# Softmax sums streamed over GpSimd's pair sums, with both query halves in one attend

### Which function is being tuned?

```python
q, k, v = (to_heads(q), to_heads(k), to_heads(v))          # (B * 8, 1024, 32)
attn = jax.nn.softmax(jnp.einsum('bnd,bmd->bnm', q, k) / jnp.sqrt(jnp.float32(hd)), axis=-1)
attn_out = jnp.einsum('bnm,bmd->bnd', attn, v)
...
out = alpha * attn_out + (1.0 - alpha) * v_diff            # v_diff: v diffused over the grid
out = jnp.einsum('bchw,oc->bohw', out, proj_w) + proj_b[None, :, None, None]
```

### Which lines change?

Before, an attend served one unit: two heads' values and two heads' ones in the four 32-column tiles of TensorE, with one PSUM bank to each query half. After:

- `unit_of` alternates the halves (u % 2), and one attend serves a round of two units: two heads' values for both query halves in the four column tiles, all in bank 4.
- The ones go to bank 5. GpSimd adds the probabilities of the second round of a group of four units onto those of the first (`sum_probs`), and one set of four ones matmuls runs over the result (`attend_sums`). The last group of an image is not added, and has two sets.
- The query/key projections and the group means leave the attend banks for bank 3, which they share with the scores of the second head: they wait until its exponential has read it, and the next score of that head waits until they are drained.
- VectorE's reciprocals of the sums, in four pieces a half, become a Ln while ScalarE drains the sums and an Exp with scale -1.
- The row tiles go two to each odd unit in units 0 to 7, one on each side of the attend, and none in the even units there; before they had four uneven lists.
- The last attend of an image follows the first value projection of the next, and the output projection follows the diffusion.
- The exponentials of a group's second round go to their own buffer, `prob_odd`; the low part of the mix shares `v_diffused`'s place; the sum over the images (`feat_d`) is waited for only before the next use.

```diff
-SECOND_QUAD_AT = dict(zip((0, 2, 4, 7), QK))
-FIRST_QUAD_AT = dict(zip((2 * UNITS + 2, 2 * UNITS + 4, 2 * UNITS + 6, 2 * UNITS + 10), QK))
-DRAIN_AT = {NT + 1: 0, 1: 1}
-RECIP_AT = {UNITS + 10: (0, 0), 2 * UNITS + 2: (0, 1), 3 * UNITS + 10: (1, 0)}
+SECOND_QUAD_AT = dict(zip((3, 5, 7, 9), QK))
+FIRST_QUAD_AT = dict(zip((2 * UNITS + 3, 2 * UNITS + 5, 2 * UNITS + 7, 2 * UNITS + 9), QK))
+DRAIN_AT = {UNITS * (pair + 1) + 1: pair for pair in range(PAIRS - 1)}
+DRAIN_SUMS_AT = {UNITS * (pair + 1) + 3: pair for pair in range(PAIRS - 1)}
...
-ROW_TILES = ((2, 1, 0, 2, 1, 1, 2, 1, 1, 1, 0, 1, 1, 2, 0, 0),
-             (0, 1, 1, 2, 1, 1, 2, 1, 1, 1, 0, 2, 2, 1, 0, 0),
-             (0, 0, 2, 2, 1, 1, 1, 2, 1, 0, 0, 2, 2, 2, 0, 0),
-             (0, 0, 2, 2, 2, 2, 1, 2, 1, 0, 0, 2, 1, 1, 0, 0))
+ROW_TILES = ((0, 2, 0, 2, 0, 2, 0, 2, 1, 1, 1, 2, 1, 2, 0, 0),) * PAIRS
...
+        K = Uses(sem("quad_ready"), sem("quad_free"), bank[3], ["means"] + [(quad, *j) for quad in range(2) for j in QK])
...
+            def sum_probs(b, group, half):
+                pair, u = group // 4, 4 * (group % 4) + 2 + half
+                for ab in range(2):
+                    T[ab].wait_drained(pool, b, ("score", pair, u))
+                pool.wait_ge(prob_used, FREE + b * ROUNDS + 2 * group + 1)
+                even = prob_at(pair, u - 2)
+                pool.tensor_tensor(even, even, prob_at(pair, u), ALU.add).then_inc(prob_summed, 1)
...
-            def attend(b, pair, u, ahead):
...
-                for i in range(2):
+            def attend(b, n):
+                pair, t = divmod(n, NT)
...
+                for half in range(2):
                     for ab in range(2):
                         h = 2 * pair + ab
-                        col = (ab + 2 * ((pair + i) % 2)) * HD
-                        last = pe.matmul(O[half][col:col + HD, :], ones[:, 0:HD] if i else v[:, t, h * HD:(h + 1) * HD],
-                                         prob[:, u % 4, ab, :], start=t == 0, stop=t == NT - 1, tile_position=(0, col))
+                        col = (2 * half + ab) * HD
+                        last = pe.matmul(O[0][col:col + HD, :], v[:, t, h * HD:(h + 1) * HD],
+                                         prob_at(pair, 2 * t + half)[:, ab, :], start=t == 0, stop=t == NT - 1,
+                                         tile_position=(0, col))
                 last.then_inc(prob_used, 1)
+
+            def attend_ones(b, pair, u, first, final):
+                for half in range(2):
+                    for ab in range(2):
+                        col = (2 * half + ab) * HD
+                        last = pe.matmul(O[1][col:col + HD, :], ones[:, 0:HD], prob_at(pair, u + half)[:, ab, :],
+                                         start=first, stop=final, tile_position=(0, col))
+                last.then_inc(sums_used, 1)
...
+                if group < GROUPS - 1:
+                    pe.wait_ge(prob_summed, FREE + b * ADDS + 2 * group + 2)
+                    attend_ones(b, pair, 4 * m, m == 0, m == 3)
...
-            def scores(b, pair, u):
+            def scores(b, pair, u, quad_used):
...
+                    if ab and quad_used is not None:
+                        K.wait_drained(pe, *quad_used)
...
-                    if u % 2 and n > 1:
-                        for last in (n - 2, n - 1):
-                            attend(b, *divmod(last, UNITS), ahead)
...
+                    if n % 2 and n >= 3:
+                        attend(b, (n - 3) // 2)
+                    if n % 4 == 3 and n >= 7:
+                        attend_sums(b, (n - 7) // 4)
...
                     if n in SECOND_QUAD_AT:
-                        if n == 0:
-                            pe.wait_ge(attended_out, FREE + 2 * b * HALVES)
+                        T[1].wait_drained(pe, b, ("score", pair, u))
                         project_qk(b, 1, *SECOND_QUAD_AT[n])
...
+            def drain_sums(b, pair):
+                act.wait_ge(sums_used, FREE + b * SUMS + (pair + 1) * 4 + (pair == PAIRS - 1))
+                to = slice(2 * HD * (pair % 2), 2 * HD * (pair % 2 + 1))
+                for half in range(2):
+                    act.activation(den[to, half * HALF:(half + 1) * HALF], O[1][2 * HD * half:2 * HD * (half + 1), :], ACT.Ln)\
+                        .then_inc(sums_out, 1)
+
+            def invert_sums(b, quad):
+                act.wait_ge(sums_out, FREE + 2 * (b * PAIRS + 2 * quad + 2))
+                act.activation(den[:, :], den[:, :], ACT.Exp, scale=-1.0).then_inc(inverted, 1)
...
-                act.wait_ge(prob_used, FREE + b * ALL_UNITS + max(pair * UNITS + u - 3, 0))
+                group = 4 * pair + u // 4
+                if u % 4 < 2:
+                    act.wait_ge(sums_used, FREE + b * SUMS + max(group - 1, 0))
+                elif group:
+                    act.wait_ge(prob_used, FREE + b * ROUNDS + 2 * group)
+                    act.wait_ge(prob_summed, FREE + b * ADDS + 2 * group - 1 + u % 2)
...
-                for piece in range(RECIPS):
-                    invert_sums(b - 1, 1, 1, piece)
```

More of the change, by code:

```diff
@@ L48 @@
 QK = ((0, 0), (0, 1), (1, 0), (1, 1))
-SECOND_QUAD_AT = dict(zip((0, 2, 4, 7), QK))
-FIRST_QUAD_AT = dict(zip((2 * UNITS + 2, 2 * UNITS + 4, 2 * UNITS + 6, 2 * UNITS + 10), QK))
-DRAIN_AT = {NT + 1: 0, 1: 1}
-RECIP_AT = {UNITS + 10: (0, 0), 2 * UNITS + 2: (0, 1), 3 * UNITS + 10: (1, 0)}
[L53 to L57, removed]
+SECOND_QUAD_AT = dict(zip((3, 5, 7, 9), QK))
+FIRST_QUAD_AT = dict(zip((2 * UNITS + 3, 2 * UNITS + 5, 2 * UNITS + 7, 2 * UNITS + 9), QK))
+DRAIN_AT = {UNITS * (pair + 1) + 1: pair for pair in range(PAIRS - 1)}
+DRAIN_SUMS_AT = {UNITS * (pair + 1) + 3: pair for pair in range(PAIRS - 1)}
+MIX_AT = {2 * UNITS + 5: (0, 0), 2 * UNITS + 7: (0, 1)}
+MIX_HI_AT = {2 * UNITS + 8: (0, 0), 2 * UNITS + 10: (0, 1)}
+MIX_LO_AT = {2 * UNITS + 9: (0, 0), 2 * UNITS + 11: (0, 1)}
+ROUNDS = PAIRS * NT
+GROUPS = ROUNDS // 2
+SUMS = GROUPS + 1
+ADDS = 2 * (GROUPS - 1)
 UNFOLD_ROWS_AT = {0: 0, UNITS: 1}
@@ L294, in attention_phase @@
         unfold = sb("unfolded_y", [P, 2, H, HW])
-        vd = sb("v_diffused", [P, CT, N])
+        vd, vd_at = sb_at("v_diffused", [P, CT, N])
+        fl = over("mix_lo", [P, CT, N], F32R, vd_at)
         mx = sb("row_max", [P, 2, NT, 2])
@@ L301, in attention_phase @@
         vf = [over(f"v_folded_{part}", [P, 4, FT, C], F32R, room_at + k * 8192) for k, part in enumerate(("hi", "lo"))]
-        prob = over("prob", [P, 4, 2, HALF], F32, room_at)
+        prob_even = over("prob_even", [P, 4, 2, HALF], F32, room_at)
         att = over("attended", [P, N], F32, room_at + 16384)
@@ L500, in attention_phase @@
         prob_used = sem("prob_used")
+        sums_used = sem("sums_used")
+        prob_summed = sem("prob_summed")
         attended_out = sem("attended_out")
+        sums_out = sem("sums_out")
         scaled_made = sem("scaled_made")
@@ L529, in unit_of, with prob_at, quad_used_at @@
         def unit_of(u):
[L530 to L537, removed]
+            return u % 2, u // 2
+        def prob_at(pair, u):
+            group = 4 * pair + u // 4
+            return prob_even[:, 2 * (group % 2) + u % 2] if u % 4 < 2 else prob_odd[:, u % 2]
+        def quad_used_at(b, n):
+            if n in SECOND_QUAD_AT:
+                return b, (1, *SECOND_QUAD_AT[n])
+            if n in FIRST_QUAD_AT:
+                return b + 1, (0, *FIRST_QUAD_AT[n])
+            return (b + 1, "means") if n == MEANS_AT else None
         def next_pair(b, pair):
@@ L693, in unfold_columns @@
                 pool.wait_ge(pool_unfold, b * 4 + 2 * c + 2)
-                if c == 0:
-                    pool.wait_ge(mixl_made, FREE + b * 4)
+                if c == 0 and not (isinstance(b, int) and b == 0):
+                    for m in range(CT):
+                        Q[m].wait_ready(pool, b - 1, ("proj", 1))
                 to = vd[:, c, :].rearrange("p (y x) -> p y x", y=H)
@@ L716, in sum_normed @@
                 Q[1].wait_drained(pool, b, ("spread", 1))
+                pool.wait_ge(feat_added, FREE_DMA + b * 16)
                 pool.sem_inc(feat_asked, 1)
                 pool.dma_start(feat_d, xw[:, :, 4:4 + N], accum_op=ALU.add).then_inc(feat_added, 16)
-                pool.wait_ge(feat_added, (b + 1) * 16)
-                pool.sem_inc(feat_done, 1)
+            def sum_probs(b, group, half):
[5 more added lines that the diff above has]
+                pool.tensor_tensor(even, even, prob_at(pair, u), ALU.add).then_inc(prob_summed, 1)
             def turn(b, post, ahead):
                 for n in range(ALL_UNITS):
+                    group, half = divmod(n - 4, 4)
+                    if group >= 0 and half < 2:
+                        sum_probs(b, group, half)
                     if n in UNFOLD_ROWS_AT:
@@ L748, in turn @@
                     sum_normed(b - 1)
-            for s in [u.free for u in M + T + Q + K] + [mixl_made, prob_used, mix_made, rowmax_made,
```

(150 more changed lines are left out.)

65 lines of the change are left out of this document (26 added, 39 removed).

### Where does the old version spend its time?

The page is one execution under the profiler, slowest core; times in us unless marked ns, Lnnn a source line. Parts: engine busy times, 40 slices in busy tenths (PEclk is TensorE's granted clock), DMA queues, the critical chain, the costliest instruction groups (busy, mean ns, idle before and its releaser), DMA issues. The chain is left out here.

```text
span 3151.9 us, 43262 instructions
## 1 busy us (share of the span) xinstructions
PE 2940.3 (93%) x15220; PEld 1949.0 (62%) x15220; DVE 1838.8 (58%) x3276; ACT 1581.6 (50%) x2876; POOL 476.4 (15%) x334
## 2 busy tenths in 40 slices
PE   4899999999999999999999997789999999999998
PEld 3434555555555555455455554568888888888887
DVE  3564565565565565565565553246666666666666
ACT  1444554554554554554554453335555555555554
POOL 3121222222222222222222102400000000000000
PEclk9998999999999999999999998869999999999999
DMA  3112114114114114113113113110000000000000
GB/s 104 34 21 68 21 21 108 21 21 108 21 21 108 21 21 108 21 25 105 21 25 91 21 21 94 67 42 21 34 7 33 13 33 33 7 33 18 28 20 13
DMA packets 40202, 130.63 MB, mean 41 GB/s; under 512 B 6728, under 2 KB 16080, under 8 KB 34768
## 3 DMA queue, kind: packets, MB, share of 16 engines
q1 hardware_dynamic: 35808, 112.59, 13.2%
q0 software_dynamic: 4208, 15.73, 1.9%
HBM read 43.89 MB, written 33.55 MB: 25 GB/s over the span
## 5 line engine op out<-in xcount | busy, mean ns | idle before, releaser
L1311 DVE TENSOR_REDUCE row_max<-bank 128x1 f32<-128x512 f32 x1024 | 658.3, 685 | 493.5 <-PE bank L837 492.3
L1130 ACT ACTIVATE prob<-bank 128x512 f32<-128x512 f32 x1024 | 557.2, 597 | 436.3 <-PE bank L888 433.4
L867 PE MATMUL bank<-prob,v 128*32 128x512 f32 x2048 | 512.9, 623 | 0.0
L867 PE MATMUL bank<-prob,ones 128*32 128x512 f32 x2048 | 512.2, 623 | 0.0
L837 PE MATMUL bank<-stack 96*128 96x512 f32 x1024 | 418.4, 462 | 73.7 <-DVE row_max L1311 29.7
L888 PE MATMUL bank<-stack 98*128 98x512 f32 x1024 | 398.5, 460 | 16.6 <-ACT prob L1130 11.5
L837 PEld LDWEIGHTS bank<-stack 96*128 96x128 f32 x1024 | 177.0, 191 | 352.4 <-DVE row_max L1311 167.1
L1770 ACT ACTIVATE z<-z,norm_shift,norm_scale 128x512 f32<-128x512 f32 x256 | 199.2, 778 | 259.1 <-DVE h_lo L1814 259.1
L1759 ACT ACTIVATE z<-z,norm_shift,norm_scale 128x512 f32<-128x512 f32 x256 | 198.9, 777 | 224.7 <-DVE h_lo L1801 166.0
L1801 DVE TENSOR_TENSOR h_lo<-z,h_hi 128x512 fp32r<-128x512 f32 x256 | 176.7, 690 | 225.6 <-ACT h_hi L1761 225.5
L888 PEld LDWEIGHTS bank<-stack 98*128 98x128 f32 x1024 | 186.6, 193 | 114.2 <-ACT prob L1130 54.4
(11 more groups left out here) (198 smaller groups left out, 4871.1 us busy)
## 6 DMA issues: line engine op xcount, KB each, us to landing
stack<-qk_parts SPq DMA_DIRECT2D x192, 256.0 KB, 4.9
xin<-x SPq DMA_DIRECT2D x8, 1024.0 KB, 5.7
x<-x SPq DMA_DIRECT2D x8, 1024.0 KB, 4.9
tokens_after_attention<-x SPq DMA_DIRECT2D x8, 1024.0 KB, 3.9
tokens_normed<-xn_padded SPq DMA_DIRECT2D x8, 1024.0 KB, 8.1
x_normed<-tokens_normed SPq DMA_DIRECT2D x8, 1024.0 KB, 4.8
tokens<-tokens_after_attention SPq DMA_DIRECT2D x8, 1024.0 KB, 4.8
out<-tokens POOLq DMA_DIRECT2D x16, 512.0 KB, 3.2
```

Source lines behind the costliest of these rows:

```text
L867: last = pe.matmul(O[half][col:col + HD, :], ones[:, 0:HD] if i else v[:, t, h * HD:(h + 1) * HD], prob[:, u % 4, ab, :], start=t == 0, st ...
L1130: act.activation(prob[:, u % 4, ab, :], T[ab].tile[:, :], ACT.Exp, scale=HEAD_SCALE)\
L1311: dve.tensor_reduce(mx[:, h % 2, t, half:half + 1], M[half].tile[:, :], AXX, ALU.max)\
```

### How fast was the old version?

| | before |
|---|---|
| median of 3 runs | 3156.84 us |
| profiled execution, its own time | 3153.49 us |
| its span | 3151.9 us |
| TensorE busy (matmul) | 2940.3 us, 93% |
| VectorE busy | 1838.8 us, 58% |
| ScalarE busy | 1581.6 us, 50% |
| GpSimd busy | 476.4 us, 15% |
| attends (L867), first and last start | 104.1 and 1928.7 us |

### Did it help?

The kernel now needs 3.5% more time.

The changed kernel took 3267.19 us (median of 4 runs, 3263.76 to 3271.5) against 3155.9 us before (4 runs, 3154.4 to 3157.4). The ratio is 1.0353, 95% interval 1.0335 to 1.0371: 3.5% slower, 111 us.

A forecast was written before the change was run, and what follows sets the result against it. Attention was taken as bound by TensorE's in-order stream, busy 286.5 of 300 us. The sum 3157 - 103 - 20 + 15 + 50 gave 3099 us; it predicted 3097 us, 8 times in 10 between 3045 and 3145.

The forecast's parts named there:

- The shared bank: Score bank 3, also holding query/key projections: second-head scores wait for drains, 62 waits at 0.8 us, 50 us lost.
- The saved stream: Ones matmuls in TensorE's attends: four units need 0.86 us less, in 120 groups, 103 us off the time.
- GpSimd's sums: 240 GpSimd additions of 128x1024 at 2.38 us, 571 us, said to fit on average; 15 us charged for late sums.
- Relief of VectorE and a covered last attend: VectorE loses its reciprocals and an image's last attend no longer waits alone: 20 us less, an estimate.
- slow case: Full 1.6 us bank waits (100 us) and GpSimd holding up exponentials (another 35 us): 3170 us; slower had chance 0.15.

### Why was the prediction wrong?

The prediction was 3097 us, in a range of 3045 to 3145 us, and the kernel took 3267 us, 111 us more than the kernel before. Two things failed. The largest single cost, 77 us for the new order of the row tiles, has no term in the sum. And what the shorter stream of TensorE saves was taken off the time in full, with TensorE's other waits and its clock left as they were.

**The main cause: the new list of row tiles puts the first tiles of a pair ahead of their data.** The change fills unit 1 of each pair with two row tiles, one of them before the unit's scores. In pairs 1 to 3 these tiles read stacks that can be refilled only when the pair before has left them. In the stretch looked at, the last exponential of that pair ended at 1199.78 us, the third DMA for the first stack landed at 1205.96 us, and TensorE, whose instructions stand in program order, waited for it from 1202.79 to 1206.00 us. It stood so 24 times, 81.8 us in all against 10.2 us before. With only these two tiles moved from unit 1 to unit 2 the kernel took 3190 us, 77 us less, and that wait fell to 11.3 us. The prediction does not mention the new list: it put it at nothing without a reason and never asked when each tile's stack lands. The old lists have nothing in units 0 and 1 of pairs 2 and 3 and only a tile behind the attend in unit 1 of pair 1, which hints at the deadline.

**The shared bank: about right.** The prediction charged 50 us for scores that wait until a projection has been drained from the score bank (62 waits of 0.8 us). The trace has 53 waits of 1.1 us, 57.8 us. With seven of the eight projections of an image in another bank the kernel took 3232 us, 35 us less. The net cost is less than the wait, since 12.5 us came back as waits on row maxima. Both edits together gave 3154 us, so these two causes are as large as the 111 us between the kernels, while the forecast saving is missing.

**The saved stream: the work was right, the time was not.** The prediction took off 103 us for 120 sets of ones matmuls at 0.86 us (the block that it read has steps of 0.45, 0.43 and 0.43 us, so the size is fair). Putting the ones matmuls back in every round, without GpSimd's sums, on the kernel with the later tiles cost 72 us (3190 to 3261 us). That is what the saving is worth in this order of work. The table shows where the rest went; "at clock 0.50" is TensorE's busy time inside those stretches of the trace in which the granted clock is 0.50.

| profiled execution, us | span | TensorE busy | of it at clock 0.50 | not busy |
|---|---|---|---|---|
| before | 3151.9 | 2940.3 | 164.5 | 211.6 |
| after | 3269.9 | 2903.9 | 320.5 | 366.0 |
| after, two tiles later | 3197.9 | 2888.4 | 268.2 | 309.5 |
| the same, ones in every round | 3258.9 | 2970.9 | 231.6 | 288.0 |
| after, two tiles later, projections in another bank | 3149.6 | 2869.6 | 240.8 | 280.0 |
| after, old tile lists, projections in another bank | 3137.9 | 2879.8 | 252.8 | 258.1 |

An attend takes 1.94 us at the lower clock and 1.06 us at the full one, so half of the time at clock 0.50 is an estimate of what the lower clock costs. By it the ones matmuls in every round add 101 us of work at full clock (2970.9 - 115.8 against 2888.4 - 134.1 us), as forecast, but TensorE is then at the lower clock less (18 us of cost) and idle 21.5 us less, part of it in shorter waits for VectorE and ScalarE. These two executions lie 61 us apart, the medians 71 us. Between the kernels before and after the same estimate gives 114 us less work at full clock, 78 us more for the lower clock and 154 us more idle: 118 us more, the difference of the spans. The attends themselves are busy only 59 us less (515.9 to 456.7 us).

**Relief of VectorE and a covered last attend: not seen.** The prediction took off 20 us for them. VectorE lost its reciprocals and is busy 100 us less (1838.8 to 1738.5 us), but it was already idle for 42% of the span before the change, and TensorE's waits on row maxima stayed (29.7 and 28.0 us). Neither part was tried alone.

**GpSimd's sums: over-charged.** The prediction charged 15 us and built its slow case on them, with GpSimd 60% busy; it is 49% busy (146 of 300 us, 1000 to 1300 us). With 8 of 512 columns added, and all waits kept, the kernel took 3274 us: no difference. GpSimd waits 654 us ahead of its sums for TensorE; it has time to spare. The Trainium skill, "SBUF — State Buffer", section "Summary: rules for kernel authors", says that of a VectorE instruction with two SBUF inputs and a GpSimd operation that reads SBUF, the second to issue waits until the first is done. No run here tests it: of VectorE's 48 instructions on `attended`, `v_diffused` and `mix_lo` with two SBUF inputs, none overlaps a GpSimd addition in the trace after.

**The clock was left out.** The sum used durations at full clock throughout. The granted clock was 0.969 over the span before and 0.944 after, and by the estimate above the lower clock costs 78 us more than before. Around a wait of 3.2 us it fell to 0.50 and came back about 6 us after work resumed, so an attend in that stretch took 1.94 us in place of 1.06 us. Behind 23 of the 24 waits on a stack the clock is at 0.50, from within the wait or from at most 1.3 us after it. The Trainium skill, "TensorE: Matmul & The Clock Gate", section "What's actually happening", has it that the clock is gated by how busy the engine has been, at 1.2 or 2.4 GHz; the trace agrees, its clock is 0.50 or 1.00 of full speed and nothing else. The 77 us of the two tiles hold some of this: with them moved, TensorE is idle 56.5 us less and busy 15.5 us less with the same instructions.

**What stays open.** From before to after the runs give 3156 - 72 (saved stream) + 77 (first tiles) + 35 (bank) + 21 (rest of the new tile list) = 3217 us, if the costs add as the first two did and the 72 us hold in each kernel. The 21 us are what the four old lists of row tiles gave back in place of the new one. The other 50 us or so are not pinned down by a run. Their place is known in part: in the kernel with the old lists and the other bank TensorE is still idle 46.5 us more than before, with waits on row maxima (44.8 us, 29.7 before), on the stacks (23.1, 10.2 before) and on `v_folded_lo` between two images (12.9 us, not in the list of before), and the granted clock is 0.954. An attend for each round in place of a block of two units is a further candidate. None was tried alone.

### What carries over to other kernels?

When a schedule moves work earlier on an engine that runs in program order, look up for each moved item when its inputs are ready, the DMAs first: two tiles one unit too early cost 77 us here, more than the 72 us that leaving out 120 of 256 sets of ones matmuls brought. A wait behind a shared buffer can be priced from its drain chain, but what it costs in the end can be less: 58 us of waits cost 35 us. Work taken from the busiest engine may come back as waits for the others and as a lower clock (101 us of work, 72 us of time); try the reverse edit to see what it is worth.

### What was not expected of the hardware?

- A wait of 3.21 us on TensorE was followed by about 6 us at a granted clock of 0.50, after work had resumed. The fall began within the wait (0.82 in its last microsecond). The same clock stands behind 23 of the 24 waits of this kind, of 1.8 to 4.4 us.
- 240 GpSimd additions of 128x1024 (566 us) beside VectorE and ScalarE cost no time that the runs can tell: VectorE's row maxima took 686 ns with them and 685 ns before, and cutting the additions to 8 columns left the time unchanged.
- Two waits on different causes added up when removed (77 + 35 against 113 us, each within some 14 us), though both are spread over the same images.
